# Window and causal attention with experts: low weight parts in pieces, normalisation on ScalarE, value bias folded, no idle products

## What was changed

The low parts of weight chunks 4 to 9 are taken by GpSimd in 14 pieces (P3a to P5h) in place of 6 whole chunks, and each piece waits until the logits of a named phase of maxima are complete (GATE). The residual additions of the output bias (R) go from GpSimd to VectorE. The value bias is no longer added to v; a product of it with Wo (phase B) is added to the output bias. ScalarE copies v, clears the odd rows of q (G4o, L2o) and normalises the tokens (L1y, E1y), all of which VectorE did. T1 stands behind G2a and G2b of pair 0, identb and ident are loaded later and from another queue, the orders of all phases are new, and FILL is empty.

```diff
     "tensor": """
-        T1.0 G2a.0 G2b.0 T2.0 G3a.0 G3b.0 G2a.1 G2b.1 G3c.0 G3d.0 G3a.1 G3b.1 G3c.1 G3d.1 G4q.0 G4k.0 T3.0 M3.0 M2.0 M1.0 M0.0 T6.0
-        Mr1.0 Mr0.0 Ws0.0 Ws1.0 Ws3.0 G4q.1 G4k.1 Ws2.0 Wv0.0 Wv3.0 M0.1 Wv1.0 M3.1 M1.1 M2.1 Wv2.0 Mr0.1 Wt0.0 Wt1.0 Mr1.1 Ws0.1
+        G2a.0 G2b.0 T1.0 G3a.0 G2a.1 T2.0 G2b.1 G3b.0 G3c.0 G3d.0 G3a.1 G3b.1 T3.0 G3c.1 G3d.1 T6.0 G4q.0 G4k.0 M0.0 M1.0 Mr0.0
+        G4q.1 Ws1.0 M2.0 G4k.1 Ws0.0 M0.1 M3.0 M1.1 Wv1.0 M2.1 Mr0.1 Mr1.0 B.0 M3.1 Wv0.0 Ws2.0 Ws3.0 Ws0.1 Wt0.0 Mr1.1 Wt1.0 Wv3.0
...
     "scalar": """
-        P1.0 P2.0 G2b.0 G3a.0 T2.0 G3b.0 G2b.1 G3c.0 G3d.0 G3a.1 G3n.0 G3b.1 T2x.0 G3c.1 G3d.1 G4q.0 G4k.0 P5.0 P4.0 Mr0.0 P3.0
+        P1.0 G2b.0 P2.0 G3a.0 T2.0 G2b.1 G3b.0 G3c.0 G3d.0 T2x.0 G3n.0 G3a.1 G3b.1 G3c.1 G3d.1 G4q.0 G4k.0 G3n.1 P4.0 G4o.0 Mr0.0
...
     "vector": """
-        G1.0 T1.0 G2a.0 P1.0 G2b.0 P2.0 G3x.0 G1.1 G3a.0 G2a.1 G3b.0 G2b.1 T2.0 G3x.1 G3c.0 G3d.0 G3n.0 G3a.1 G3m.0 G3b.1 G3c.1
-        G4b.0 G3d.1 T3.0 G4o.0 M3.0 M2.0 G3n.1 M1.0 M0.0 T5.0 G3m.1 Ws0.0 Ws3.0 G4b.1 Ws1.0 Ws2.0 M0.1 M3.1 M1.1 M2.1 G4o.1 Wt1.0
+        G1.0 G2a.0 G2b.0 P1.0 G3x.0 P2.0 G1.1 T1.0 G2a.1 G3a.0 G2b.1 G3x.1 T2.0 G3b.0 G3c.0 G3d.0 G3n.0 T3.0 G3m.0 G3a.1 G3b.1 T5.0
+        G3c.1 G4b.0 G3d.1 M0.0 G3n.1 M1.0 G3m.1 M2.0 Ws1.0 G4b.1 M0.1 M3.0 M1.1 Ws0.0 M2.1 B.0 M3.1 R.0 Ws2.0 Ws3.0 Wt0.0 Wt1.0 R.1
...
     "gpsimd": """
-        P3.0 P4.0 P5.0 R.0 R.1 P6.0
+        P3a.0 P3b.0 P4a.0 P4b.0 P4c.0 P4d.0 P5a.0 P5b.0 P5c.0 P5d.0 P5e.0 P5f.0 P5g.0 P5h.0 P6.0
...
-FILL = {("G2b", 1): 4, ("G3a", 0): 12, ("G3a", 1): 4, ("LM1a", 1): 4, ("M3", 0): 5, ("S13", 0): 4, ("Wt0", 1): 8, ("Wv3", 0): 4, ("X4", 0): 4}
+FILL = {}
...
+GATE = {"P3a": ("M0", 0), "P3b": ("M1", 0), "P4a": ("M0", 1), "P4b": ("M1", 1), "P4c": ("M2", 1), "P4d": ("M3", 1), "P5a": ("LM1a", 0), "P5b": ("LM1b", 0), "P5c": ("LM1c", 0), "P5d": ("LM2a", 0), "P5e": ("LM2b", 0), "P5f": ("LM2c", 0), "P5g": ("LM1a", 1), "P5h": ("LM1b", 1)}
...
+LOWS = {f"P3{'ab'[k]}": (4 + k, slice(W_CO, W_LQK)) for k in range(CT)}
+LOWS |= {f"P4{'abcd'[n]}": (6 + n % 2, slice(W_LQK + 512 * (n // 2), W_LQK + 512 * (n // 2) + 512)) for n in range(4)}
+LOWS |= {f"P5{'abcdefgh'[n]}": (8 + n % 2, slice(W_EXP + 512 * (n // 2), W_EXP + 512 * (n // 2) + 512)) for n in range(8)}
...
                 if n == 4:
                     sp.dma_start(gn_c[1][:], x_chan[1].rearrange("c p t -> p c t")).then_inc(x_second, 16)
-                    sp.dma_start(bv_bc[:], bv.partition_broadcast(P)).then_inc(bv_loaded, 16)
+                    sp.dma_start(identb[:], c_identb).then_inc(identb_loaded, 16)
+                    sp.dma_start(ident[:], c_ident).then_inc(ident_loaded, 16)
...
-                if phase == "R":
-
-                    pool.wait_ge(consts_loaded, 16 * CONSTS)
-                    pool.wait_ge(xnat_loaded[i], 16)
-                    pool.tensor_tensor(res[i][:], res[i][:], bo_bc[:].unsqueeze(1).to_broadcast([P, NT, D]), ALU.add).then_inc(res_ready[i], 1)
-                if phase in ("P3", "P4", "P5"):
-
-                    for n in (2 * int(phase[1]) - 2, 2 * int(phase[1]) - 1):
-                        k, (a, b) = W_CHUNKS[n]
-                        pool.wait_ge(w_high[n], 1)
-                        pool.tensor_tensor(w_l[:, k, a:b], raw[k][:, a:b], w_h[:, k, a:b].bitcast(F32), ALU.subtract).then_inc(w_low[n], 1)
+                if phase in LOWS:
+
+                    n, own = LOWS[phase]
+                    k = W_CHUNKS[n][0]
+                    pool.wait_ge(w_high[n], 1)
+                    if phase in GATE:
+                        filled(pool, *GATE[phase])
+                    pool.tensor_tensor(w_l[:, k, own], raw[k][:, own], w_h[:, k, own].bitcast(F32), ALU.subtract).then_inc(w_low[n], 1)
...
-                    act.activation(sq[i][:, t], bank(phase, i)[:, 0:512], ACT.Square).then_inc(S["qk_sq"], 1)
+                    act.activation(lv[i][:, t, :, 0:DH], bank(phase, i)[:, 512:768].rearrange("p (h d) -> p h d", d=DH), ACT.Copy)
+                    act.activation(sq[i][:, t], bank(phase, i)[:, 0:512], ACT.Square).then_inc(free_of(phase, i), 1)
...
+                if phase in ("G4o", "L2o"):
...
+                    act.activation(fo[i][:], fq[i][:], ACT.Identity, scale=odd_rows[:]).then_inc(S["q_odd"], 1)
+                if phase in ("L1y", "E1y"):
...
+                    for t in range(NT):
+                        act.activation(work[i][:, t], res[i][:, t, :], ACT.Identity, bias=own[:, 7, t:t + 1], scale=own[:, 6, t:t + 1]).then_inc(S["n_norm"], 1)
...
-                for t in range(NT):
-                    v.tensor_scalar(work[i][:, t], src[:, t, :], own[:, t, 0:1], sn[phase, i][:, 6, t:t + 1],
-                                    ALU.subtract, ALU.mult).then_inc(S["n_norm"], 1)
+                v.scalar_tensor_tensor(sn[phase, i][:, 7], own[:, :, 0], -1.0, sn[phase, i][:, 6], ALU.mult, ALU.mult).then_inc(S["n_ready"], 1)
...
+                if phase == "B":
+
+                    filled(v, "B", 0)
+                    v.wait_ge(consts_loaded, 16 * CONSTS)
+                    v.tensor_tensor(b_all[:], bank("B", 0)[:, 0:D], bo_bc[:], ALU.add).then_inc(free_of("B", 0), 1)
+                if phase == "R":
+
+                    taken(v, "B", 0)
+                    v.wait_ge(xnat_loaded[i], 16)
+                    v.tensor_tensor(res[i][:], res[i][:], b_all[:].unsqueeze(1).to_broadcast([P, NT, D]), ALU.add).then_inc(res_ready[i], 1)
...
-                    wait(v, S["qk_sq"], at("qk_sq", phase, i, 1))
-                    v.wait_ge(bv_loaded, 16)
-                    v.tensor_tensor(lv[i][:, t, :, 0:DH], bank(phase, i)[:, 512:768].rearrange("p (h d) -> p h d", d=DH),
-                                    bv_bc[:].rearrange("p (h d) -> p h d", d=DH), ALU.add).then_inc(free_of(phase, i), 1)
+                    taken(v, phase, i)
...
+                if phase == "B":
+
+                    pe.wait_ge(consts_loaded, 16 * CONSTS)
+                    low_ready(4, 5)
+                    for n, (k, w) in enumerate((k, w) for k in range(CT) for w in (w_h, w_l)):
+                        o = pe.matmul(bank("B", 0)[:, 0:D], bv_c[:, k:k + 1].to_broadcast([P, P]), w[:, k, W_CO:W_LQK].bitcast(F32), start=n == 0, stop=n == 3)
+                    o.then_inc(full_of("B", 0), 1)
```

More of the change, by code:

```diff
@@ L73 @@
     "tensor": """
-        T1.0 G2a.0 G2b.0 T2.0 G3a.0 G3b.0 G2a.1 G2b.1 G3c.0 G3d.0 G3a.1 G3b.1 G3c.1 G3d.1 G4q.0 G4k.0 T3.0 M3.0 M2.0 M1.0 M0.0 T6.0
-        Mr1.0 Mr0.0 Ws0.0 Ws1.0 Ws3.0 G4q.1 G4k.1 Ws2.0 Wv0.0 Wv3.0 M0.1 Wv1.0 M3.1 M1.1 M2.1 Wv2.0 Mr0.1 Wt0.0 Wt1.0 Mr1.1 Ws0.1
-        Wt3.0 Wt2.0 WOt0.0 Ws3.1 WOt1.0 Ws1.1 WOp0.0 Ws2.1 Wv3.1 WOp1.0 Wv1.1 Wv2.1 Wv0.1 Wt0.1 Wt1.1 L1t0.0 Wt3.1 Wt2.1 WOt0.1
-        L1t1.0 WOt1.1 WOp0.1 WOp1.1 L2q.0 L2k.0 L1t0.1 LM1a.0 L1t1.1 L2v.0 LM2c.0 LM2b.0 L2q.1 LM1c.0 L2k.1 LM1b.0 L2v.1 LM1r.0
@@ L78 @@
[L78 to L81, removed]
@@ L82 @@
-        X7.0 X7.1
+        G2a.0 G2b.0 T1.0 G3a.0 G2a.1 T2.0 G2b.1 G3b.0 G3c.0 G3d.0 G3a.1 G3b.1 T3.0 G3c.1 G3d.1 T6.0 G4q.0 G4k.0 M0.0 M1.0 Mr0.0
+        G4q.1 Ws1.0 M2.0 G4k.1 Ws0.0 M0.1 M3.0 M1.1 Wv1.0 M2.1 Mr0.1 Mr1.0 B.0 M3.1 Wv0.0 Ws2.0 Ws3.0 Ws0.1 Wt0.0 Mr1.1 Wt1.0 Wv3.0
+        Ws3.1 WOt0.0 Wv2.0 Ws2.1 Wt2.0 Wt3.0 Ws1.1 WOt1.0 WOp0.0 WOp1.0 Wv0.1 Wv1.1 Wv3.1 Wv2.1 Wt1.1 Wt0.1 Wt2.1 Wt3.1 WOt0.1
+        L1t0.0 L1t1.0 WOt1.1 WOp0.1 WOp1.1 L2q.0 L1t0.1 L1t1.1 L2k.0 LM1a.0 LM1b.0 L2q.1 LM1c.0 L2k.1 LM2a.0 LM2b.0 LM1a.1 LM2c.0
@@ new lines @@
+        L2v.0 LM2a.1 LM1r.0 LM1b.1 LM1c.1 L2v.1 S10.0 S11.0 S12.0 LM2b.1 LM2r.0 V10.0 V11.0 LM1r.1 S13.0 S20.0 LM2c.1 V12.0 V13.0
+        S21.0 S22.0 LT1.0 V20.0 V21.0 S23.0 S10.1 V22.0 V23.0 LM2r.1 LOt1.0 S11.1 LT2.0 V10.1 LOp1.0 LOt2.0 V11.1 S12.1 S13.1 LOp2.0
+        S20.1 V12.1 V13.1 S21.1 S22.1 V20.1 LT1.1 S23.1 V21.1 LOt1.1 E1a1.0 E1a0.0 V22.1 V23.1 LOp1.1 LT2.1 E1b.0 LOt2.1 E1c.0 X0.0
+        X1.0 LOp2.1 X2.0 X3.0 E1a0.1 X4.0 E1a1.1 X5.0 E2t.0 E1b.1 X6.0 E1c.1 X0.1 X1.1 X2.1 X3.1 E2s.0 X4.1 E2t.1 X5.1 X7.0 X6.1
@@ L83 @@
+        E2s.1 X7.1
     """,
     "scalar": """
-        P1.0 P2.0 G2b.0 G3a.0 T2.0 G3b.0 G2b.1 G3c.0 G3d.0 G3a.1 G3n.0 G3b.1 T2x.0 G3c.1 G3d.1 G4q.0 G4k.0 P5.0 P4.0 Mr0.0 P3.0
-        G3n.1 Mr1.0 Ws0.0 Ws1.0 Ws3.0 G4q.1 G4k.1 Ws2.0 Wv0.0 Wv3.0 Wv1.0 Wv2.0 Mr0.1 Mr1.1 Ws0.1 WOt0.0 Ws3.1 WOt1.0 Ws1.1 Ws2.1
-        Wv3.1 Wv2.1 Wv1.1 L1n.0 Wv0.1 L1t0.0 WOt0.1 L1t1.0 WOt1.1 L1n.1 L2q.0 L2k.0 L1t1.1 L1t0.1 L2v.0 P6.0 L2q.1 L2k.1 L2v.1
-        LM1r.0 S10.0 S11.0 LM2r.0 Q1a.0 S12.0 S13.0 S20.0 Q1b.0 S21.0 S22.0 LM2r.1 S23.0 LM1r.1 LOt1.0 Q2a.0 Q2b.0 S10.1 S11.1 S12.1
@@ L89 @@
-        LOt2.0 S13.1 Q1a.1 S20.1 E1n.0 S21.1 Q1b.1 S22.1 E1a1.0 E1a0.0 S23.1 LOt1.1 E1b.0 Q2a.1 E1c.0 Q2b.1 LOt2.1 E1n.1 E2t.0
-        E1a0.1 E1a1.1 E1b.1 E1c.1 E2t.1
+        P1.0 G2b.0 P2.0 G3a.0 T2.0 G2b.1 G3b.0 G3c.0 G3d.0 T2x.0 G3n.0 G3a.1 G3b.1 G3c.1 G3d.1 G4q.0 G4k.0 G3n.1 P4.0 G4o.0 Mr0.0
```

(72 more changed lines are left out.)

## What the kernel has to compute

```python
def reference(x, ...):                                  # x: 32 x 16 x 16 x 256
    x = x + conv_attn(group_norm(x), Wq, Wk, Wv, bv, Wo, bo, logit_scale, cpb_w1, cpb_b1, cpb_w2)
    t = to_tokens(x)                                    # 256 tokens of 256 channels per image
    t = t + causal_attn(layernorm(t), w_qkv, w_out)     # 16 heads of 16
    t = t + ffn(layernorm(t), gate_w, gate_b, expert_w, expert_b)   # 8 experts, best 2 of them
    return from_tokens(t)

def conv_attn(x, ...):                                  # shifted 8 x 8 windows, 64 tokens each
    q, k, v = xw @ Wq.T, xw @ Wk.T, xw @ Wv.T + bv
    logits = (unit(q) @ unit(k).T) * exp(min(logit_scale, log 100)) + 16 * sigmoid(table(cpb))
    o = softmax(where(mask, -inf, logits)) @ v
    return o @ Wo.T + bo
```

## Where the time went without the edit

| | |
|---|---|
| time, median of 3 runs | 271.83 us (270.78 to 273.26) |
| profiled execution: its time, span of its slowest core | 273.89 us, 272.1 us |
| busy: TensorE, VectorE, ScalarE, GpSimd | 224.8, 182.0, 101.9, 26.7 us |
| spans of the cores, mean granted clock | 267.2 to 272.1 us at 0.83 to 0.84 (cores 0 to 3); 258.9 to 260.1 us at 0.91 (cores 4 to 7) |
| 10 to 20 us of core 0: TensorE, VectorE busy, clock | 7.30, 6.77 us, 1.00 |
| 30 to 40 us | 10.00, 8.48 us, 0.81 |
| 60 to 70 us | 1.43, 9.93 us, 0.50 |
| 80 to 90 us | 7.36, 6.71 us, 0.63 |
| 100 to 110 us | 8.87, 5.65 us, 0.66 |
| 150 to 160 us | 8.74, 6.26 us, 0.60 |
| 200 to 210 us | 9.37, 4.89 us, 1.00 |
| idle products (line 917) | 49, 17.3 us busy |

### One profiled run, no edit

How to read it: one execution, slowest core, us unless ns; L and a number is a source line. 1 busy time by engine, 2 the same in 40 slices (tenths; PEclk the granted TensorE clock), 3 DMA queues, 4 the chain that set the end, 5 groups by cost and what they waited for, 6 DMA issues and landing times. The chain is left out here.

```text
span 272.1 us, 8301 instructions; the slowest of 8 cores (258.9 to 272.1 us)
## 1 busy us (share of the span) xinstructions
PE 224.8 (83%) x3617; PEld 168.9 (62%) x3617; DVE 182.0 (67%) x359; ACT 101.9 (37%) x176; POOL 26.7 (10%) x23
## 2 busy tenths in 40 slices
PE   0289998842496979799899889799999999999995
PEld 0138886631364768488767535466765887788883
DVE  2195986799996665476585653652264778889884
ACT  1334669741260432333634444355757103100000
POOL 5000000099910000000010000000000000000000
PEclk9999888665566666688888666889999999999999
DMA  5899300000000000000000000000000000001002
GB/s 141 248 248 379 114 1 2 0 5 2 0 5 2 5 5 5 4 0 2 0 2 2 2 2 2 0 5 0 2 4 2 4 2 0 0 0 60 0 0 98
DMA packets 6899, 9.23 MB, mean 34 GB/s; under 512 B 1428, under 2 KB 5584, under 8 KB 6608
## 3 DMA queue, kind: packets, MB, share of 16 engines
q1 hardware_dynamic: 5984, 8.26, 10.2%
q10 hardware_dynamic: 720, 0.43, 0.5%
q0 software_dynamic: 160, 0.02, 0.1%
HBM read 7.66 MB, written 1.05 MB: 32 GB/s over the span
## 5 line engine op out<-in xcount | busy, mean ns | idle before, releaser
L900 PE MATMUL ps<-w_h,s_h 128*128 128x512 f32 (+1 forms) x144 | 53.2, 370 | 0.7 <-PE ps L1173 0.7
L900 PE MATMUL ps<-w_h,s_l 128*128 128x512 f32 (+1 forms) x144 | 51.3, 356 | 0.0
L900 PE MATMUL ps<-w_l,s_h 128*128 128x512 f32 (+1 forms) x144 | 51.2, 356 | 0.0
L822 DVE TENSOR_REDUCE lm<-ps 128x4 bf16<-128x1024 f32 (+1 forms) x24 | 28.2, 1218 | 19.6 <-PE ps L1122 19.6
L646 DVE SCALAR_TENSOR_TENSOR res<-ps,gates,res 128x256 f32<-128x256 f32 x64 | 30.6, 483 | 6.0 <-PE ps L900 3.7
L900 PEld LDWEIGHTS ps<-w_h,s_h 128*128 128x128 f32 x144 | 29.1, 202 | 5.6 <-issue 1.8
L560 ACT ACTIVATE probs<-ps 128x768 f32<-128x768 f32 x32 | 24.0, 810 | 21.2 <-PE ps L1157 21.2
L900 PEld LDWEIGHTS ps<-w_h,s_l 128*128 128x128 f32 x144 | 29.2, 203 | 3.3
L900 PEld LDWEIGHTS ps<-w_l,s_h 128*128 128x128 f32 x144 | 29.2, 203 | 3.2
L917 PE MATMUL ps<-identb 128*128 128x512 bf16 x49 | 17.3, 501 | 3.5 <-DVE lm L822 1.1
L412 POOL TENSOR_TENSOR w_l<-w_raw,w_h 128x256 fp32r<-128x256 f32 (+2 forms) x6 | 15.1, 2545 | 49.1 <-ACT w_h L454 49.1
(11 more groups left out here) (175 smaller groups left out, 392.0 us busy)
## 6 DMA issues: line engine op xcount, KB each, us to landing
w_raw<-in_w_all SPq DMA_DIRECT2D x2, 1024.0 KB, 14.1
w_raw<-in_w_all SPq DMA_DIRECT2D x2, 512.0 KB, 9.0
res<-in_x_nat SPq DMA_DIRECT2D x2, 512.0 KB, 10.8
out<-res SPq DMA_DIRECT2D x8, 128.0 KB, 2.0
w_raw<-in_w_all SPq DMA_DIRECT2D x2, 256.0 KB, 8.0
w_raw<-in_w_all SPq DMA_DIRECT2D x4, 128.0 KB, 7.0
fo<-in_x_chan SPq DMA_DIRECT2D x1, 512.0 KB, 9.3
fo<-in_x_chan ACTq DMA_DIRECT2D x2, 128.0 KB, 3.8
```

The source lines that it names most:

```text
L822: v.tensor_reduce(dst, src, AX.X, ALU.max).then_inc(free_of(phase, i, s), 1)
L900: o = pe.matmul(dst, lhs[a](k), rhs[b](k), start=n == 0, stop=n == len(terms) - 1)
```

## Measured

Faster: a run takes 3.6% less time than it did.

The changed kernel takes 262.13 us (261.94 to 262.2), the kernel before 272.48 us (270.78 to 273.26) on the same chip: a ratio of 0.9638, 95% interval 0.9567 to 0.9709. 254 us (245 to 263) had been forecast.

A forecast was written before the change was run, and what follows sets the result against it. TensorE carries most of the kernel (83% busy), fed by VectorE and, at the start, loads where the change acts. 271.8 - 4.5 - 11 - 1.5 + 1 = 256 us, less 2 for clock: 254, range 245 to 263.

The forecast's parts named there:

- clock in a closed gap: After the sum of 256 us: a higher TensorE clock once a gap is gone could take 2 us more, so 254.
- The start: Kernel start: T1 behind G2a and G2b and twelve idle products dropped give 4 to 5 us of a possible 6.
- The collision: At 55 to 76 us: GpSimd's block stretches VectorE's scaling of pair 1; gated pieces and moved residual additions give 10 to 12 us.
- The moved work: Normalisation, odd rows and bias leave VectorE, freeing some 12 us of it, mostly off the path: gain 1 to 2 us.
- The idle products: Those beyond the first twelve fill waits: dropping them gives back little, a lower clock may cost 1 to 2 us.
- The strongest way to end slower: TensorE at half clock through attention stages, new pieces colliding with VectorE there: 20 us given back, 276 us; slower 0.03.

## Review

### Why the prediction landed in its range, and where its sum was wrong

**The main cause of the measured 10.4 us is a clock that was held down under the kernel before, and not the work.** The kernel before took 272.48 us, the changed one 262.13. In the profiled execution of before, cores 0 to 3 had a mean granted clock of 0.83 and spans around 267.9 us, cores 4 to 7 0.91 and 259.6: 8.3 us between dies that do the same work. No core of the changed kernel was held in any of its four executions. That the other executions of before, 270.8 to 273.3 us, were held too is inferred from their times. On three other chips that kernel took 264.1 to 268.4 us in each of the 15 executions in which all cores were free, and 272.3 us or more in each of the 14 with held cores.

The work itself is worth 1 to 4 us, an estimate from three comparisons. The median span of the free cores (the measure used from here on) is 1.3 us less than on the four free cores of the profiled execution of before. On one other chip the change without its gates took 262.47 us, 2.6 less than the kernel before with all cores free there. And the changed kernel's 262.13 us is 4.1 less than the median of those 15 executions.

The level in the held stretches was 0.81. The Trainium skill, "TensorE: Matmul & The Clock Gate", section "Seeing it yourself", tells of a peak-current limit that takes a whole die to 13/16 of the full clock and holds it there while the load lasts. The trace agrees on the level, and on the whole die in this execution; in others only two cores of a die were held (with the pieces alone, cores 4 and 5 at 0.84 beside 0.93 and 0.96 on cores 6 and 7), and in many none. There the measurement decides.

Whether the change makes this rarer is open, but the counts point to its orders. With the old orders, whatever else was changed, 31 of 50 executions had held cores; with the new ones 7 of 31, and on one of the chips 11 of 18 against none of 8. Dropping the idle products from the kernel before did not end it (three of five), nor did putting them into the changed kernel bring it (none of four).

So the forecast of 254 us landed in its range by luck. It took 16 us of work and 2 us of clock in a closed gap off 271.8 us, a time with held cores by the inference above, and had no term for the held clock; the work gave 1 to 4 us, and the clock most of the rest.

**The work: a gain of 8.5 us, a loss of about 8.6, and 1.4 of it won back.**

| kernel | free cores, against those of before on its chip |
|---|---|
| the kernel before with gated pieces, output bias on VectorE | -8.5 us |
| and odd rows, copy of v and value bias moved | -5.4 us |
| and normalisation on ScalarE | +0.1 us |
| and new orders, no idle products: the change | -1.3 us |

The rows come from three chips and the chip of the result, each set against its own runs of the kernel before, and the last step is no larger than the scatter.

**The start (forecast 4 to 5 us): right to 15.8 us, given back behind it.** The averaging product came at 9.93 us and not 12.98, held by the load of its own matrix, and the first projection at 15.76 and not 19.89, 4.1 us sooner. But the idle products had also lifted the clock: the first projection's products have 0.63 us each and not 0.39, and at the scaling of pair 0 the lead is 2.6 us (33.4 against 36.0, medians of the free cores). No run changes the start alone.

**The collision (forecast 10 to 12 us): the mechanism was right, the size a little high.** GpSimd's block had stretched pair 1's scaling from 0.22 and 2.36 us to 4.41 and 8.72. With the pieces and the output bias alone changed, those lengths were back, and the free cores went from 259.85 to 251.35 us. What I had wrong is the role of the gates: with every gate taken out of the changed kernel it took 262.47 us. Its orders put the scaling at 46 to 48 us, just before GpSimd starts, and what GpSimd then stretches (ring products from 1.28 to 2.35 us a pair) costs nothing measurable.

**The moved work (forecast a gain of 1 to 2 us): the step of the sum that failed, with the wrong sign in the old orders.** I had counted some 12 us of relief for VectorE and not what the receiving queue does. With all work moved and the old orders the free cores took 262.05 us, 0.1 over those of before, and with only normalisation put back on VectorE 256.7, 5.4 under them. ScalarE takes 2.07 us for four tiles that took VectorE 1.38, starts after one more small operation of VectorE, and holds its in-order queue meanwhile, so that TensorE's transposes waited up to 2.7 us for a copy behind it, a wait that no core had with normalisation back on VectorE. The rest of the moved work cost 3 us, most of it seen in the window stage; which of its parts is not shown. In the new orders the cost is not shown: with normalisation put back into the changed kernel the free cores stood 2.45 us under before and not 1.3, inside the scatter. The value bias' product, 3.6 us of TensorE, cost nothing measurable in the new orders: without it they stood 1.6 us under before.

**The idle products (forecast 1 us lost without them): small in the old orders, larger and of the other sign in the new.** Without them the kernel before had 259.5 us on its free cores and not 259.85. With them put back the changed kernel had 262.45, against 258.75 for the change without gates on the same chip. Where those 3.7 us arise is not shown.

**Where the lead went inside the changed kernel.** It is 16.6 us ahead of before at pair 1's scaling, 5.9 at the first statistics, 2.3 when the causal maxima begin, 0.6 at the end. A loss on the way is read in these lines, ScalarE and TensorE on core 5 of the changed kernel:

```profile
112.25 2.08 ACT L553 ACTIVATE qkf<-res,sn_L1n 128x256 f32<-128x256 f32 x4 [0.88 <-DVE sn_L1n L640]
113.48 0.63 PE L943 MATMUL ps<-ident,qkf 128*128 128x128 f32 x4 [2.46 <-ACT qkf L553]
...
114.85 0.65 PE L918 MATMUL ps<-s_h,w_h 128*128 128x512 f32 x1
```

The transposes of pair 1 stand ahead of the keys of pair 0 in TensorE's order and wait 2.46 us for ScalarE; the keys' products behind them have 0.65 us and not 0.39, the granted clock being 0.50 from 116 to 118 us, its lower level. Putting the keys first did bring the maxima forward by 3 us, but the free cores then took 262.95 us, 1.0 over those of before. Whether the wait is on the path stays open, as that run also lengthened the stage behind it, from 43.1 to 50.8 us.

The strongest way to end slower, half clock through the attention stages and new collisions, did not come: on core 0 the clock was 0.50 to 0.84 from 50 to 100 us, much as before (0.50 to 0.80 on its core 5), and 1.00 from 150 to 250 us, and the pieces kept clear of pair 1's scaling.

### What to carry to other kernels

Moving work off a busy engine is no gain by itself: price the queue that receives it, for every operation behind it waits as well, and try each part alone, since here one part was worth 8.5 us and the whole 1.3 on the same measure. Two ways to avoid a collision between VectorE and GpSimd, moving the block and moving the sensitive operation, need not both be used: in the old orders the first alone won 8.5 us, and in the new orders, where the second is done, gates on the pieces added nothing measurable. On eight cores look at each core's clock before a difference is put down to the change, and before a forecast starts from a measured time.
